# Expert stage: biases carried on a constant coordinate, one eviction moved, the last add on GpSimd

## The diff under test

Coordinate 0 of the normalised token is replaced by the constant 1 (`C_x[:, :, 0:1]` is set once). The coordinates of a normalised token sum to zero, so coordinate 0 is minus the sum of the others: row 0 of the gate's and the experts' weights is subtracted from the other rows (`centre`), and row 0 then carries the biases. The transpose of the combine weights, its ScalarE copy, the four bias matmuls and VectorE's bias add go. ScalarE copies the transposed tokens between the scaled evictions of chunk 0 and of chunk 1, where it did so after both. The add that writes `h` goes from VectorE in iteration b+5 to GpSimd in iteration b+4. VectorE's eviction of the logits is a copy where it was an add. Two loads of `expert_b` after the others become one among them, and the zero-filled tiles behind them go.

```diff
                     (bvcol, bv.rearrange("h e -> e h")), (insT, ins[0]),
                     (rmod, rmod_w), (gam_w, gamma_w), (beta, beta_w.rearrange("e h d -> h e d")),
                     (borow, rows(bo, P)), (b1row, rows(b1, P)),
-                    (wx[:, :, :], expert_w.rearrange("e l d -> l e d"))]
+                    (wx[:, :, :], expert_w.rearrange("e l d -> l e d")),
+                    (gatew[:, :], gate_w), (ebrow, expert_b.unsqueeze(0))]
             for dst, src in prep:
                 sp.dma_start(dst, src, allow_slow_non_contiguous=True).then_inc(w_prep, 16)
             main = [(cols[:, 2:3], g2.unsqueeze(1)), (cols[:, 3:4], b2.unsqueeze(1)),
                     (g1row[:, :], rows(g1, P)), (bfrow[:, :], rows(bf, P)), (barow[:, :], rows(ba, P)),
-                    (wf[:, :], Wf), (wa[:, :], Wa), (gatew[:, :], gate_w), (wg[:, :], Wg),
+                    (wf[:, :], Wf), (wa[:, :], Wa), (wg[:, :], Wg),
                     (fwd[:, 0, :, :], tab_fwd_cos.rearrange("(c p) f -> p c f", c=C)),
                     (fwd[:, 1, :, :], tab_fwd_sin.rearrange("(c p) f -> p c f", c=C)),
                     (inv[:, 0, :], tab_inv_cos), (inv[:, 1, :], tab_inv_sin),
...
                     (b2col[:, :], eb2.rearrange("e d -> d e"))]
             for dst, src in main:
                 sp.dma_start(dst, src, allow_slow_non_contiguous=True).then_inc(w_main, 16)
-            sp.wait_ge(w_zero, 1)
-            for c in range(C):
-                sp.dma_start(ebz[c * E:(c + 1) * E, c, :], expert_b).then_inc(w_eb, 16)
 
 
             def load(t, r):
...
-            mm(bank[5][0:P, 0:E], inswide[:, 0:P], rmod, start=True, stop=True)
-            mm(bank[5][0:C * E, 16:17], gamT.rearrange("p c e -> p (c e)"), insmean, start=True, stop=True)
-            mm(bank[6][:, 0:E], inswide, gamT[:, 0, :], start=True, stop=True)
-            for c in range(C):
-                for e in range(E):
-                    at = (c * E + e) * C * E
-                    last = mm(bank[7][0:C * E, c * D:(c + 1) * D], inssel[:, at:at + C * E], beta[:, e, :],
-                              start=(e == 0), stop=(e == E - 1))
+            pe.wait_ge(p_ce, 3)
+            for at, e0 in ((3, 0), (4, E // 2)):
+                mm(bank[at][:, :], centre, wx[:, e0:e0 + E // 2, :].rearrange("p e d -> p (e d)"), start=True, stop=True)
+            mm(bank[5][0:1, 0:E], insmean, rmod, start=True, stop=True)
+            mm(bank[6][:, 0:E], inswide, gamT, start=True, stop=True)
+            mm(bank[6][:, E:2 * E], centre, gatew[:, :], start=True, stop=True)
+            for at, e0 in ((7, 0), (0, E // 2)):
+                last = mm(bank[at][0:1, :], insmean, beta[:, e0:e0 + E // 2, :].rearrange("p e d -> p (e d)"),
...
-            v.tensor_copy(rgrow[:, :], bank[5][0:P, 0:E])
-            v.tensor_copy(gamcol, bank[5][0:CE, 16:17]).then_inc(p_cp, 1)
-            v.tensor_copy(gamrow, bank[6][:, 0:E]).then_inc(p_cp, 1)
-            dve.wait_ge(p_cp, 4)
-            v.tensor_tensor(wx[:, :, :], wx[:, :, :], gamrow.unsqueeze(2).broadcast_to([D, E, D]), ALU.mult)\
-                .then_inc(p_cp, 1)
-            dve.wait_ge(w_eb, 32)
-            v.scalar_tensor_tensor(out=bmod[:, :, :].rearrange("p c d -> p (c d)"),
-                                   in0=ebz.rearrange("p c d -> p (c d)"), scalar=gamcol,
-                                   in1=bank[7][0:CE, 0:C * D], op0=ALU.mult, op1=ALU.add).then_inc(p_cp, 1)
+            v.tensor_copy(gamrow, bank[6][:, 0:E]).then_inc(p_rt, 1)
+            v.tensor_copy(gatew[:, :], bank[6][:, E:2 * E]).then_inc(p_rt, 1)
+            dve.wait_ge(p_rt, 1)
+            for at, e0 in ((3, 0), (4, E // 2)):
+                part = slice(e0, e0 + E // 2)
+                v.tensor_tensor(wx[:, part, :], bank[at][:, :].rearrange("p (e d) -> p e d", d=D),
+                                gamrow[:, part].unsqueeze(2).broadcast_to([D, E // 2, D]), ALU.mult)
+                v.tensor_tensor(ebrow[:, part, :], ebrow[:, part, :],
+                                gamrow[0:1, part].unsqueeze(2).broadcast_to([1, E // 2, D]), ALU.mult).then_inc(p_rt, 1)
+            dve.wait_ge(p_rt, 4)
+            v.tensor_copy(gatew[0:1, :], bank[5][0:1, 0:E]).then_inc(p_rt, 1)
+            for at, e0 in ((7, 0), (0, E // 2)):
+                part = slice(e0, e0 + E // 2)
+                v.tensor_tensor(wx[0:1, part, :], ebrow[:, part, :],
...
                     pool.wait_ge(c_add1, b + 1)
                     nc.gpsimd.tensor_tensor(C_u[:, :, 0, :], C_u[:, :, 0, :], C_u[:, :, 1, :], ALU.add)\
                         .then_inc(c_add2, 1)
+                    pool.wait_ge(c_add2, b + 1)
+                    pool.wait_ge(c_stt, E * (b + 1))
+                    nc.gpsimd.tensor_tensor(h[:, b], C_h[(r - 4) % 4], C_u[:, :, 0, :], ALU.add).then_inc(c_out, 1)
             begin(LEAD, U, phase_c)
             cruise(pool, N, LEAD, U, phase_c)
 
...
             def phase_c(t, r):
                 if isinstance(t, int) and t == 0:
                     pe.wait_ge(k_cp, 7)
-                b = t - 5
-                if is_live(b, N):
-                    s = (r - 5) % 2
-                    pe.wait_ge(c_cT, b + 1)
-                    for c in range(C):
-                        last = mm(bank[7][0:P, 128 + c * D:128 + (c + 1) * D], C_cT[s], bmod[:, c, :],
-                                  start=True, stop=True)
-                    last.then_inc(c_B, 1)
                 b = t - 1
                 if is_live(b, N):
                     s = (r - 1) % 2
...
                            start=True, stop=True).then_inc(c_E, 1)
                 b = t - 4
                 if is_live(b, N):
-                    s = (r - 4) % 2
-                    pe.wait_ge(c_c, b + 1)
-                    wait(pe, c_hb, b)
-                    tr(bank[7][0:C * E, 0:P], C_c[s].rearrange("p c e -> p (c e)"), ident[0:P, 0:P])\
-                        .then_inc(c_CT, 1)
                     for c in range(C):
                         wait(pe, c_act, C * (b - 1) + c + 1)
                         mm(bank[4 + 2 * c][0:P, :], C_xT[(r - 4) % 4][:, c * P:(c + 1) * P],
...
                 if is_live(b, N):
                     s = (r - 2) % 2
                     wait(act, c_T, b - 1)
-                    normalise(b, C_h[(r - 2) % 4], [C_x[s][:, c, :] for c in range(C)], C_sc[s], c_sc, c_x)
+                    normalise(b, C_h[(r - 2) % 4][:, :, 1:], [C_x[s][:, c, 1:] for c in range(C)], C_sc[s], c_sc, c_x)
                 if is_live(t, N):
                     s = r % 2
                     wait(act, c_I, t - 1)
                     factor = wfreq[:, t:t + 1] if isinstance(t, int) else wfreq[:, bass.ds(t, 1)]
                     fn(C_G[s], spectra[:, t], ACT.Copy, scale=factor).then_inc(c_G, 1)
-                b = t - 4
-                if is_live(b, N):
+                def scaled(b, c):
                     s = (r - 4) % 2
-                    act.wait_ge(c_CT, b + 1)
-                    wait(act, c_B, b - 1)
-                    copy(C_cT[s], bank[7][0:C * E, 0:P]).then_inc(c_cT, 1)
-                b = t - 4
-                if is_live(b, N):
-                    s = (r - 4) % 2
-                    wait(act, c_add1, b)
-                    for c in range(C):
-                        act.wait_ge(c_E, 4 * b + c + 3)
-                        for e in range(E // 2):
-                            last = fn(C_t[:, c, e, :], bank[4 + 2 * c][0:P, e * D:(e + 1) * D], ACT.Copy,
-                                      scale=C_c[s][:, c, E // 2 + e:E // 2 + e + 1])
-                        last.then_inc(c_act, 1)
+                    if c == 0:
+                        wait(act, c_add1, b)
+                        act.wait_ge(c_c, b + 1)
+                    act.wait_ge(c_E, 4 * b + c + 3)
+                    for e in range(E // 2):
+                        last = fn(C_t[:, c, e, :], bank[4 + 2 * c][0:P, e * D:(e + 1) * D], ACT.Copy,
+                                  scale=C_c[s][:, c, E // 2 + e:E // 2 + e + 1])
+                    last.then_inc(c_act, 1)
+
+                if is_live(t - 4, N):
+                    scaled(t - 4, 0)
                 b = t - 2
                 if is_live(b, N):
                     act.wait_ge(c_T, b + 1)
                     wait(act, c_E, 4 * (b - 3))
                     copy(C_xT[(r - 2) % 4], bank[1][:, 0:TP]).then_inc(c_xT, 1)
+                if is_live(t - 4, N):
+                    scaled(t - 4, 1)
                 b = t - 3
                 if is_live(b, N):
                     s = (r - 3) % 2
...
 
             for s in range(2):
                 v.memset(C_lg[s], LOWEST)
+                v.memset(C_x[s][:, :, 0:1], 1.0)
                 v.memset(C_sel[s], LOWEST).then_inc(c_set2, 1)
             dve.wait_ge(c_set2, 2)
             dve.wait_ge(b_res, N)
...
                     s = (r - 4) % 2
                     dve.wait_ge(c_exp, b + 1)
                     v.tensor_reduce(C_sm[s], C_ex[s], AX.X, ALU.add).then_inc(c_sum, 1)
```

(78 more changed lines are left out.)

## The program it belongs to

```python
def _L0_ffn_ref(x, Ins_tk, gate_w, expert_w, expert_b, gamma_w, beta_w, rmod_w):
    xf = x.reshape(-1, L)
    ins = Ins_tk[0]
    router_gamma = jnp.mean(ins @ rmod_w, axis=0)
    logits = xf @ gate_w + router_gamma
    probs = jax.nn.softmax(logits.astype(jnp.float32), axis=-1)
    rw, sel = jax.lax.top_k(probs, TOP_K)
    combine = jnp.sum(jax.nn.one_hot(sel, E, dtype=rw.dtype) * rw[..., None], axis=1)
    gam = jnp.mean(ins @ gamma_w.T, axis=0)
    bet = jnp.einsum('nh,ehd->ed', ins, beta_w) / N_I
    eo = jnp.einsum('nl,eld->end', xf, expert_w) + expert_b[:, None, :]
    mod = gam[:, None, None] * eo + bet[:, None, :]
    out = jnp.einsum('ne,end->nd', combine, mod)
    return out.reshape(Bx, Cx, OUT_LEN)
...
h = h + _L0_ffn_ref(_layernorm(h, axis=-1), ...)
```

## The kernel as it stood

| | |
|---|---|
| median of 3 runs | 1869.91 us |
| the profiled execution, its span | 1865.56 us, 1863.6 us |
| busy over the span: PE, DVE, ACT, POOL | 89%, 79%, 55%, 55% |
| four batches of stage C, from 822.43 to 846.10 us | 23.67 us |
| busy there: PE, DVE, ACT, POOL | 23.67, 21.21, 15.79, 13.06 us |
| granted TensorE clock there, as a share of full speed | 1.00 |
| eviction of the gate's logits (L1382, DVE) there | 167 ns mean |

### Its profile

One profiled execution on the slowest core, in us unless ns is written; L12 is line 12 of the kernel. 1 busy time (PEld: TensorE's weight loads), 2 busy tenths in 40 slices (PEclk: granted clock), 3 DMA queues, 4 the chain that ended last, 5 costly groups with the idle time before them and its releaser, 6 DMA issues.

```text
span 1863.6 us, 43841 instructions
## 1 busy us (share of the span) xinstructions
PE 1663.7 (89%) x10854; PEld 1364.1 (73%) x10854; DVE 1469.5 (79%) x5867; ACT 1022.8 (55%) x2690; POOL 1019.3 (55%) x1875
## 2 busy tenths in 40 slices
PE   3999999998888879999999888884499999999997
PEld 2899999998667666555666477773388888888886
DVE  2999999997888858888888889999766666666662
ACT  0655565555677746666666577772354444444441
POOL 1767766775777735555555566662444444444440
PEclk8999999999999989999999999997799999999999
DMA  5111101110000000000000000000000000000000
GB/s 127 36 29 31 30 29 29 31 30 5 1 0 0 0 1 1 0 0 0 0 0 0 1 1 0 0 0 1 1 9 17 18 16 14 16 16 16 14 16 25
DMA packets 55004, 26.19 MB, mean 14 GB/s; under 512 B 8348, under 2 KB 54440, under 8 KB 54952
## 3 DMA queue, kind: packets, MB, share of 16 engines
q1 hardware_dynamic: 54952, 25.58, 5.0%
HBM read 17.48 MB, written 8.09 MB: 14 GB/s over the span
## 4 chain that ended last, share of the span: by engine, by line
PE 71%; DVE 17%; issue 6%; ACT 2%; SPq 2%; POOL 1%; DVEq 1%; DMA 0%; ACTq 0%; POOLq 0%
PE bank L753 6%; PE bank L916 6%; PE bank L606 6%; PE bank L638 6%; PE bank L891 6%; PE bank L765 6%; PE bank L737 4%; PE bank L905 4%; PE bank L883 4%; PE bank L624 3%; PE bank L628 3%; DVE E_xl L1593 3%; PE bank L927 3%; PE bank L648 3%; PE bank L727 2%
## 5 line engine op out<-in xcount | busy, mean ns | idle before, releaser
L555 POOL TENSOR_TENSOR narrow<-E_P,gates 124x488 f32<-124x488 f32 x128 | 125.9, 1005 | 176.6 <-PE bank L927 176.6
L1623 DVE TENSOR_SCALAR wide<-bank,b2col 128x244 f32<-128x244 f32 x128 | 60.5, 473 | 152.8 <-PE bank L891 152.8
L461 POOL TENSOR_TENSOR narrow<-narrow,mhalf 124x2 f32<-124x2 f32 (+1 forms) x192 | 165.3, 861 | 15.0
L1121 ACT ACTIVATE narrow<-bank,b1col 128x244 f32<-128x244 f32 x256 | 104.7, 460 | 116.7 <-PE bank L883 116.7
L1050 ACT ACTIVATE narrow<-bank,narrow 124x128 f32<-124x128 f32 x512 | 138.9, 382 | 38.8 <-PE bank L765 38.8
L459 POOL TENSOR_TENSOR narrow<-narrow,epsilon 124x2 f32<-124x2 f32 (+1 forms) x192 | 63.4, 330 | 156.4 <-DVE narrow L1201 153.7
L638 PEld LDWEIGHTS bank<-wide 128*124 128x124 f32 x1024 | 121.5, 187 | 32.8 <-issue 29.3
L1140 ACT COPY wide<-bank 122x496 f32<-122x496 f32 x128 | 67.2, 575 | 125.0 <-PE bank L927 125.0
L492 POOL TENSOR_TENSOR wide<-wide,narrow 124x512 f32<-124x512 f32 x128 | 130.5, 1041 | 9.4 <-DVE narrow L1253 9.4
L891 PE MATMUL bank<-narrow,w 128*128 128x244 f32 x512 | 129.6, 375 | 2.6 <-DVE wide L1623 2.6
L753 PE MATMUL bank<-wx,narrow 128*124 128x512 f32 x256 | 127.6, 621 | 0.0
(11 more groups left out here) (226 smaller groups left out, 4865.4 us busy)
## 6 DMA issues: line engine op xcount, KB each, us to landing
wide<-in_x_dram SPq DMA_DIRECT2D x64, 64.0 KB
wide<-in_x_dram SPq DMA_DIRECT2D x64, 62.0 KB
out_dram<-h SPq DMA_DIRECT2D x64, 62.0 KB
wide<-in_x_dram SPq DMA_DIRECT2D x64, 61.5 KB
out_dram<-h SPq DMA_DIRECT2D x64, 61.5 KB
w<-in_L_ffn_W_dram SPq DMA_DIRECT2D x1, 1024.0 KB
wide<-in_L_ffn_beta_w_dram SPq DMA_DIRECT2D x1, 512.0 KB
wx<-in_L_ffn_expert_w_dram SPq DMA_DIRECT2D x1, 512.0 KB
```

What stands on the lines that cost most here:

```text
L461: nc.gpsimd.tensor_tensor(rstd, ve, mhalf[0:ve.shape[0], 0:ve.shape[1]], ALU.pow).then_inc(r_sem, 1)
L555: nc.gpsimd.tensor_tensor(E_PG[0][:, c], E_P[s][:, c, :, :], gate.unsqueeze(2).broadcast_to([P, E, K]), ALU.mult).then_inc(e_PG, 1)
L1121: fn(E_hm[k][:, f, :], bank[3 + k][:, f * Q4 * K:(f + 1) * Q4 * K], ACT.Gelu, bias=b1col[:, e0 + k, f:f + 1], scale=1.0).then_inc(e_hm, 1)
```

## A guess before measuring

A loop over two batches, 11.84 us with some 0.2 of slack, was taken to bound the kernel: +0.50 less 0.11 less 0.2 made +0.1 us a batch, +6 us, less 1 to 1.5; forecast 1875 us, range 1864 to 1885.

## On the chip

Slower: a run takes 0.91% more time than it did.

The changed kernel takes 1882.03 us, the median of 5 runs, against 1869.84 us before: a ratio of 1.0091, 95% interval 1.006 to 1.0122, slower by 12.2 us by the medians. The ratio is taken over all runs; that of the medians alone is 1.0065. Three of the five runs lie at 1881.8 to 1882.0 us; the profiled one is the longest, 1897.22 us with a span of 1894.9 us, and what sets it apart is TensorE's clock at the beginning of stage C, told at the end.

A forecast was written before the change was run, and what follows sets the result against it.

The forecast's parts named there:

- TensorE loses 0.73 us a batch, 47 us in all, if nothing else takes the pace: On TensorE: the weights' transpose, 0.11 us, and four bias matmuls, 0.62, go; 47 us over 64 batches unless another loop paces.
- VectorE's next write of its accumulator must wait for GpSimd's last add: On VectorE: a GpSimd add of 0.75 us replaces a VectorE add of 0.43, and the accumulator's next write waits for it.
- The loop through that wait goes on over VectorE's accumulations, TensorE's matmuls and ScalarE's evictions, over two batches: Through TensorE, ScalarE, GpSimd and VectorE: a loop spanning two batches, 11.84 us, with some 0.2 us of slack.
- The added add and its hand-overs lengthen the path by 0.17 us: From GpSimd to VectorE's write: add of 0.75 for 0.43, a 0.17 us operation moved ahead, and hand-overs; +0.17 us together.
- The moved copy costs 0.33 us over two batches: On ScalarE: the token copy, 0.42 us, now precedes the second chunk's eviction; 0.33 counted in the two-batch loop, as neighbours overlap.
- +0.1 us a batch, +5 us in all: Two-batch loop: +0.50 less 0.11 less 0.2 slack, +0.2 us, +0.1 a batch, +6 us, before 1 to 1.5 given back.
- Fewer loads and a shorter drain give back 1 to 1.5 us: Outside the two-batch loop: the loads that go and a shorter drain take 1 to 1.5 us off the kernel.
- The way to the other side, less contention shortening GpSimd's big add: GpSimd's first add or VectorE's tail 0.4 us shorter under lighter VectorE load: 5.8 us a batch, near 1862; faster overall 0.24.

## Afterwards

### Why the prediction had the direction and not the size

The main cause of the 12.2 us: with the last add on GpSimd, the reuse of the accumulator's four buffers closes a loop of one batch between GpSimd and VectorE. GpSimd's three adds of an old batch free the buffer; VectorE writes a young batch into it and takes its statistics; GpSimd computes the inverse root of the layer normalisation from these; only then, in its own order, come its next adds. The loop takes 6.20 us, where TensorE's work before took 5.92: in twelve batches of the changed kernel, from 840.16 to 914.55 us, the chain of waits holds nothing else. What shows it: with the accumulation in buffers of its own, same work and same engines, the kernel took 1837.99 us, 44 us below the changed kernel's 1882.03; with the last add alone put back on VectorE it took 1869.62.

- **TensorE loses 0.73 us a batch, 47 us in all, if nothing else takes the pace.** The size was right, and something else took the pace. With eight accumulator buffers in place of four TensorE ran back to back in undisturbed batches at 5.13 us, near 5.92 less 0.73.
- **VectorE's next write of its accumulator must wait for GpSimd's last add.** Right, and the heart of it: VectorE stood 1.7 us a batch there, 13.5 us in eight batches.
- **The loop through that wait goes on over VectorE's accumulations, TensorE's matmuls and ScalarE's evictions, over two batches.** This step failed. That loop exists: with the last add back on VectorE it set 6.01 us a batch. But from the same wait a shorter one branches off, through the statistics and GpSimd's root to GpSimd's next adds, closed by the order of one engine's own program. With the copy alone put back, the chain held only GpSimd and VectorE and the batch took 6.15 us. The prediction counted GpSimd's added add once in a loop of two batches, so at half its price for each batch; in the loop of one batch all of it counts. That the time still came out near the forecast is in part luck: the copy was charged to a loop that did not bind, and this made up for some of what the added add was charged too little. The short loop was there before the change and could be read. In the rows below, of the kernel before, it goes from GpSimd's first add (L526) over its second, VectorE's last add and its write (L1388), and the root (L467) to the next first add: 5.90 us, and 5.74 without the 0.16 that GpSimd waited for ScalarE. That is 0.18 below TensorE's 5.92, so only 0.18 us of any addition was hidden.

```profile
827.50 1.27 POOL L526 TENSOR_TENSOR narrow<-narrow 124x512 f32<-124x512 f32 x1 [0.20 <-ACT narrow L1050]
...
828.85 0.76 POOL L529 TENSOR_TENSOR narrow<-narrow 124x256 f32<-124x256 f32 x1
...
829.75 0.42 DVE L1375 TENSOR_TENSOR h<-narrow 124x256 f32 x1 [0.74 <-POOL narrow L529]
...
830.39 0.43 DVE L1388 TENSOR_TENSOR narrow<-bank,h 124x256 f32<-124x256 f32 x1
...
831.84 0.20 POOL L467 TENSOR_TENSOR narrow<-nought,narrow 124x2 f32<-124x2 f32 x1 [2.23 <-DVE narrow L1201]
...
833.40 1.27 POOL L526 TENSOR_TENSOR narrow<-narrow 124x512 f32<-124x512 f32 x1 [0.16 <-ACT narrow L1050]
```

- **The added add and its hand-overs lengthen the path by 0.17 us.** Mis-sized: from the end of GpSimd's second add to VectorE's write lay 0.78 us before (829.61 to 830.39, in the rows just shown) and 1.14 us after (929.00 to 930.14), so 0.36. With the 5.74 us of the short loop before, this alone makes 6.10 of the 6.20. The last add waits for two semaphores and began 0.26 us after the second add's end, where the second began 0.07 after the first; what makes up the 0.26 was not tested.
- **The moved copy costs 0.33 us over two batches.** It was charged to the binding loop and is not in it. Put back alone it brought some 5 us of the 12, to 1875.96, but the loop stayed, at 6.15 us. The move seems to have a use that the prediction did not see: with the last add and the copy both back in their old places, and so the biases alone left of the change, a loop of TensorE and ScalarE through the copy set 5.86 us a batch and the kernel took 1863.3 us. With the copy between the chunks, and the accumulation in buffers of its own, a batch took 5.49 us, which that loop would not have allowed. No run had the separate buffers with the copy at the end, so this part is argued.
- **+0.1 us a batch, +5 us in all.** The steady batches lost 0.28 us, nearly three times that; 60 of them would be 17 us. The whole is 12.2, because the mean batch of stage C before was longer than its steady one: 377.9 us from the first to the last of its 64 big adds (697.1 to 1075.0) make 6.0 us a batch, not 5.92; 63 times 0.2 are 12.6.
- **Fewer loads and a shorter drain give back 1 to 1.5 us.** No run shows this term. The first big add of stage C began at 697.1 us before, and at 697.1, 696.3, 697.5 and 696.7 us with the last add, the copy, or both put back and with the separate buffers; from the last big add to the end were 788.6 us before and 789.9, 789.3, 788.4 and 790.1 in these.
- **The way to the other side, less contention shortening GpSimd's big add.** It did not happen: the add took 1268 ns at the median after and 1271 before.

### What to carry to other kernels

When work moves to another engine to unload a bottleneck, list every loop that passes its new place and divide each by the number of batches that it spans. The largest quotient sets the pace; added time counts in full in a loop of one batch and by half in one of two, and a loop that closes through a single engine's program order is easily missed. A wait for a buffer to come free ties a young batch to an old one: when work is put ahead of the release, give the buffer to fewer operations or have more of them, as here a separate accumulator turned +12 us into -29. A lower busy share on the old bottleneck with waits of equal size on two other engines facing each other is the sign of such a loop.

### What the runs showed of the hardware

**In some runs of the changed kernel TensorE's clock came up late.** In the profiled run of the changed kernel these are three stretches of stage C (length, busy of the engines, granted clock):

```profile
690.00:710.00 20.00, 18.34 (x60) 10.37 (x60) 11.87 (x73) 8.88 (x30) 9.35 (x20) 0.76 0.00 0
...
770.00:790.00 20.00, 17.16 (x66) 9.47 (x65) 13.99 (x73) 11.69 (x41) 11.40 (x20) 0.91 0.00 0
790.00:810.00 20.00, 15.68 (x67) 9.44 (x68) 14.69 (x85) 12.46 (x42) 13.28 (x24) 1.00 0.00 0
```

Until about 785 us the clock falls between its two levels, 1.2 and 2.4 GHz, in the mean of each stretch; a batch's first four expert matmuls take up to 3.77 us, where at the full clock they take 1.98. In the kernel before, without gaps on TensorE, the mean over the same first 20 us was 0.93 and 1.00 from then on. Two of the five runs of the change, 1889.5 and 1897.2 us, have a mean clock of 0.966 and 0.964 over the kernel, the other three 0.975. Gaps alone do not bring it about: with the copy alone put back TensorE was busy for 17.8 of the 20 us from 690 to 710, and the clock was 0.96 in them and 1.00 after. What makes the difference stays open.

**A small VectorE operation can last as long as GpSimd's big one.** In the kernel with the accumulation in its own buffers, a VectorE operation on 16 elements a partition took 1.03 us, and ended with the GpSimd add beside it:

```profile
850.20 1.27 POOL L520 TENSOR_TENSOR narrow<-narrow 124x512 f32<-124x512 f32 x1 [1.19 <-ACT narrow L1030]
...
850.46 1.03 DVE L1349 SCALAR_TENSOR_TENSOR narrow<-narrow 124x16 f32<-124x16 f32 x1
```

The Trainium skill, "SBUF — State Buffer", section "SBUF: two separate sides", says that a VectorE operation with two SBUF inputs and a GpSimd operation that reads SBUF take one pair of ports by an exclusive lock for a whole instruction. These rows agree: 851.47 and 851.49 us are the two ends. So does the whole stage: of the 64 operations of this line 63 ran beside GpSimd's first add, lasted 0.21 to 1.04 us, and ended 0.03 us after it; the one with no such add beside it took 0.16. It did not set the pace of the changed kernel, where VectorE stood 1.7 us a batch behind it.

**Unrolling by eight batches cost 58 us.** With stage C's loop unrolled by eight batches in place of four, and nothing else beside the change, the kernel took 1940.01 us. VectorE shows holes of 2.3 and 2.7 us there in which it waited for nothing that the profile shows, and the page counts 61 packets on one of the instruction queues, where the changed kernel has 27. That the holes are the loading of instructions fits these numbers and was not tested. The granted clock fell too, to 0.85 from 800 to 1070 us against 1.00, and a batch's first four expert matmuls took up to 3.77 us there; how much of the 58 us is the holes and how much the clock was not parted.
